# A two-layer graph attention kernel: two units of each pass moved into the idle score buffer, and the last XORs of a pass moved up

**Profiler page.** One profiled execution on the slowest core, in us unless ns is written; L12 is line 12 of the kernel. 1 busy time (PEld: TensorE's weight loads), 2 busy tenths in 40 slices (PEclk: granted clock), 3 DMA queues, 4 the chain that ended last, 5 costly groups with the idle time before them and its releaser, 6 DMA issues.

```text
span 722.7 us, 22925 instructions
## 1 busy us (share of the span) xinstructions
PE 621.5 (86%) x9998; PEld 538.1 (74%) x9998; DVE 559.2 (77%) x1035; ACT 518.8 (72%) x479; POOL 139.0 (19%) x158
## 2 busy tenths in 40 slices
PE   0899999999999943999998999989999989999940
PEld 0775666666666623998997998989999989989940
DVE  5894666664655455879979979979969989889978
ACT  1783655455454347999889898898898898898711
POOL 0000010100001110320411312202203203204592
PEclk9999999999999965899999999998999999999985
DMA  7873899999887023891991984954956937929912
GB/s 244 321 285 117 329 384 337 370 347 374 335 334 292 17 73 90 163 187 49 197 200 27 199 190 78 199 137 79 199 136 129 195 91 141 202 78 193 208 51 78
DMA packets 34784, 138.32 MB, mean 191 GB/s; under 512 B 3840, under 2 KB 12928, under 8 KB 25216
## 3 DMA queue, kind: packets, MB, share of 16 engines
q0 software_dynamic: 13824, 50.34, 37.4%
q1 hardware_dynamic: 20000, 86.19, 31.4%
q10 hardware_dynamic: 864, 0.36, 0.2%
HBM read 82.28 MB, written 4.26 MB: 120 GB/s over the span
## 4 chain that ended last, share of the span: by engine, by line
PE 58%; ACT 16%; DVE 13%; issue 6%; DMA 6%; SPq 0%; ACTq 0%; DVEq 0%
PE ps L1396 28%; PE ps L1319 23%; ACT arena_a L684 9%; ACT arena_b L684 5%; DMA arena_a<-adjT 5%; PE ps L1277 4%; PE ps L1261 2%; DVE arena_b L1041 2%; DVE arena_a L1032 2%; DVE arena_a L1023 1%; DMA arena_b<-in_x_dram 1%; PE ps L1255 1%; DVE arena_a L780 1%; DVE arena_b L1053 0%; DVE hx L1222 0%
## 5 line engine op out<-in xcount | busy, mean ns | idle before, releaser
L1396 PE MATMUL ps<-arena_b,arena_a 128*128 128x99 bf16 x6144 | 296.0, 209 | 31.5 <-DVE arena_a L1032 16.5
L1396 PEld LDWEIGHTS ps<-arena_b,arena_a 128*128 128x128 fp8e4 x6144 | 283.2, 98 | 38.5 <-issue 30.2
L684 ACT ACTIVATE arena_a<-arena_a,nsj 128x2048 int8<-128x2048 f32 x136 | 264.0, 1994 | 30.6 <-PE ps L1396 29.4
L1319 PE MATMUL ps<-arena_b,adjT 128*128 128x388 bf16 x1024 | 174.4, 327 | 1.5 <-DVE arena_b L834 1.5
L1319 PEld LDWEIGHTS ps<-arena_b,adjT 128*128 128x128 fp8e4 x1024 | 99.0, 97 | 67.8 <-issue 1.8
L1032 DVE TENSOR_TENSOR arena_a<-arena_a,adjT 128x1024 uint32<-128x1024 uint32 x96 | 114.5, 1218 | 37.6 <-ACT arena_a L684 37.4
L536 POOL DMA_DIRECT2D arena_a<-adjT x80 | 77.3, 972 | 280.7 <-PE ps L1396 280.7
L570 ACT ACTIVATE adjT<-ps 128x1024 uint16<-128x1024 uint16 x64 | 62.3, 1019 | 81.1 <-PE ps L1277 81.0
L1396 PE MATMUL ps<-arena_b 128*128 128x99 bf16 x2048 | 104.8, 211 | 13.0 <-DVE arena_b L1041 12.3
L1396 PEld LDWEIGHTS ps<-arena_b 128*128 128x128 fp8e4 x2048 | 98.1, 100 | 14.2 <-DVE arena_b L1041 13.2
L684 ACT ACTIVATE arena_b<-arena_a,nsj 128x2048 int8<-128x2048 f32 x48 | 93.2, 1993 | 6.3 <-PE ps L1396 6.3
(11 more groups left out here) (161 smaller groups left out, 468.9 us busy)
## 6 DMA issues: line engine op xcount, KB each, us to landing
arena_a<-in_adj_dram SPq DMA_DIRECT2D x64, 1024.0 KB, 6.9
arena_a<-adjT POOLq DMA_DIRECT2D x80, 512.0 KB, 6.8
arena_a<-si_rows SPq DMA_DIRECT2D x8, 1024.0 KB, 7.1
arena_b<-adjT POOLq DMA_DIRECT2D x16, 512.0 KB, 8.4
arena_b<-in_x_dram SPq DMA_DIRECT2D x4, 512.0 KB, 7.3
arena_b<-in_x_dram SPq DMA_DIRECT2D x16, 128.0 KB, 5.0
x_rows<-arena_b SPq DMA_DIRECT2D x16, 128.0 KB, 2.4
arena_a<-x_rows SPq DMA_DIRECT2D x2, 1024.0 KB, 7.8
```

Of the source, the lines that this page charges most:

```text
L684: last = nc.scalar.activation(unit_i8[slot(u)][:, :, p], srow[g], ACT.Sign, scale=-1.0, bias=nsj[:, h, jj * 4 + 2 * k + p:jj * 4 + 2 * k + ...
L1319: last = nc.tensor.matmul(ps_l0[s % 2][B % 2], adj_f8[:, J // 2, B * P:(B + 1) * P, J % 2], v0[:, J, :], start=(J == 0), stop=(J == NB - 1))
L1396: return nc.tensor.matmul(ps_acc[:, n // 2, at:at + W1], unit_f8[slot(u)][:, n * P:(n + 1) * P, p], v1[:, group].rearrange("q s c -> q (s ...
```

**Old kernel.**

- median of 3 runs: 726.64 us (726.03 to 729.93)
- profiled execution, its own time: 724.6 us
- its span: 722.7 us
- TensorE busy (matmul): 621.5 us, 86%
- VectorE busy: 559.2 us, 77%
- ScalarE busy: 518.8 us, 72%
- mean granted TensorE clock: 0.955

**Computes.**

```python
def reference(x, adj, ...):              # x: 4096 x 128, adj: 4096 x 4096 of 0/1
    h = relu(layernorm(x));  x = x + L0_gnn(h, adj, ...)
    h = relu(layernorm(x));  x = x + L1_gnn(h, adj, ...)
    return x

def L1_gnn(x, adj, W, a, gamma, beta):   # 4 heads of 32 columns
    h = (x @ W).reshape(N, H, D)
    si, sj = einsum('nhd,d->nh', h, a1), einsum('nhd,d->nh', h, a2)
    e = si[:, :, None] + sj.T[None, :, :]
    e = where(e > 0, e, 0.2 * e)
    e = where(adj > 0, e, -9e15)
    attn = softmax(e, axis=-1)
    return layernorm(einsum('nhm,mhd->nhd', attn, h)) * gamma + beta
```

**Patch.** Units 0 and 1 of a pass are held in the score buffer that this pass does not read (slots 8 to 11, two for each parity); the other 14 units of a pass go round the ring of eight. So a score row is loaded later, when the far matrix of unit 1 of the pass before has been used, and the compare of unit 0 waits until all compares of the pass before have read their row. On VectorE the second half's compare of a unit stands directly ahead of its AND; the XOR of unit 13 follows the pass's last AND, those of units 14 and 15 follow the first AND of the next pass, and the sums follow the first AND of the pair after, ahead of the second. Value-chunk steps of the first two pairs move behind the sums.

```diff
@@ buffers
+        units += [arena_a[:, n * 4096:(n + 1) * 4096] for n in range(4)]
...
-        rest_in = [sem(f"rest_in{n}") for n in range(RING)]
+        rest_in = [sem(f"rest_in{n}") for n in range(RING + 4)]
...
         def slot(u):
-            return u % RING
+            w, n = u // NU, u % NU
+            return RING + 2 * (1 - w % 2) + n if n < 2 else (w * (NU - 2) + n - 2) % RING

         def user_before(u):
-            return u - RING if u >= RING else None
+            place = u // NU * (NU - 2) + u % NU - 2 - RING
+            return None if u % NU < 2 or place < 0 else place // (NU - 2) * NU + place % (NU - 2) + 2
@@ sync
-                rows(0, g)
+                if g == 0:
+                    rows(0, g)
...
-            with sp.Fori(1, HEADS) as h:
-                for g in range(2):
-                    wait_value(sp, cmp_act, h * (2 * NU) + (g + 1 - 2) * NU)
-                    wait_value(sp, cmp_dve, h * (2 * DVE_CMPS) + (g + 1 - 2) * DVE_CMPS)
-                    rows(h, g)
+            for w in range(1, 2 * HEADS):
+                sp.wait_ge(cmp_act, (w - 1) * NU)
+                sp.wait_ge(cmp_dve, (w - 1) * DVE_CMPS)
+                sp.wait_ge(rest_used, (w - 1) * NU + 2 + 2)
+                rows(w // 2, w % 2)
+            sp.wait_ge(rest_used, (2 * HEADS - 1) * NU + 2 + 2)
@@ scalar, compare_unit
-                if u == 6:
+                if u % NU == 0 and u > 0:
+                    act.wait_ge(cmp_act, u)
+                    act.wait_ge(cmp_dve, u // NU * DVE_CMPS)
+                if u == 8:
@@ vector, pair
-                if at == 3:
+                if at == 4:
...
-                for k in range(2):
+                def take(k):
                     if 2 * jj + k in DVE_UNITS:
                         compare_second(h, g, jj, k)
+                    keep_near(h, g, jj, k)
+                def low(at): ...            # v1_low of V1_STARTS[at], if there
+                def first_rest(at): ...     # v1_first_rest, likewise
+                def product(at): ...        # v1_product, likewise
+                take(0)
+                if before and jj == 0:
+                    flip_far(*before, NU - 2)
+                    flip_far(*before, NU - 1)
                 if before and jj == 1:
-                    flip_far(*before, NU - 1)
-                keep_near(h, g, jj, 0)
-                if before and jj == 0:
-                    flip_far(*before, NU - 3)
+                    sums(*before)
+                    first_rest(at - 2)
+                    product(at - 1)
...
-                keep_near(h, g, jj, 1)
-                if before and jj == 0:
-                    flip_far(*before, NU - 2)
-                if before and jj == 1:
-                    sums(*before)
-                if jj > 1 and 2 * jj - 4 < NU - 3:
+                take(1)
+                if jj == PAIRS - 1:
+                    flip_far(h, g, NU - 4)
+                    flip_far(h, g, NU - 3)
+                elif jj == 2:
+                    for n in range(4):
+                        flip_far(h, g, n)
+                elif jj > 3:
                     flip_far(h, g, 2 * jj - 4)
                     flip_far(h, g, 2 * jj - 3)
                 if before and jj == 2:
+                    low(at - 5)
+                    product(at - 1)
                     fin_near(*before)
...
-                if at - 2 in V1_STARTS:
-                    v1_first_rest(dve, *V1_STARTS[at - 2])
+                if not before or jj != 1:
+                    first_rest(at - 2)
...
-                if at - 4 in V1_STARTS:
-                    v1_low(dve, *V1_STARTS[at - 4])
-                if at in V1_STARTS:
-                    v1_product(dve, *V1_STARTS[at])
+                if not before or jj != 1:
+                    low(at - 4)
+                if not before or jj > 1:
+                    product(at)
@@ vector, after the last pass
-            flip_far(H, 1, NU - 3)
             flip_far(H, 1, NU - 2)
             flip_far(H, 1, NU - 1)
```

More of the change, by code:

```diff
@@ L1123, in pair, with low, first_rest, product @@
                     dve.wait_ge(srow_in[g], h * 16 + 16)
-                if at == 3:
+                if at == 4:
                     for n in range(2):
                         dve.wait_ge(x1_stored[n], 16 * (NT // 2))
-                for k in range(2):
+                def take(k):
                     if 2 * jj + k in DVE_UNITS:
                         compare_second(h, g, jj, k)
+                    keep_near(h, g, jj, k)
+                def low(at):
+                    if at in V1_STARTS:
+                        v1_low(dve, *V1_STARTS[at])
+                def first_rest(at):
+                    if at in V1_STARTS:
+                        v1_first_rest(dve, *V1_STARTS[at])
+                def product(at):
+                    if at in V1_STARTS:
+                        v1_product(dve, *V1_STARTS[at])
+                take(0)
+                if before and jj == 0:
+                    flip_far(*before, NU - 2)
+                    flip_far(*before, NU - 1)
                 if before and jj == 1:
-                    flip_far(*before, NU - 1)
-                keep_near(h, g, jj, 0)
-                if before and jj == 0:
-                    flip_far(*before, NU - 3)
+                    sums(*before)
+                    first_rest(at - 2)
+                    product(at - 1)
                 if before and jj == 3:
```

**Effect.** Run time went up by 0.6%.

The changed kernel took 731.76 us (median of 20 runs) against 726.0 us before (20 runs): a ratio of 1.006, interval 1.0035 to 1.0085. It became slower by about 0.6%, where a gain of 0.8% was forecast.

What follows compares the result with a forecast made beforehand. The prediction took TensorE as the limit, stopped at pass ends by waits for VectorE's XORs (12.3 us); 5.4 us at value-chunk boundaries and about 1.5 us of lost rate made about -6.5 us: 720.5 us, range 712 to 728.

Steps and rivals of the forecast that it cites:

- the sum: Over the seven pass boundaries: 5.4 us plus about 1.5 us gained, nothing for four boundaries, little for slots; about -6.5 us.
- the gap at the boundary goes and reappears at the bank sums: At a pass's end, TensorE's wait for XORs goes; the gap moves to the bank sums, behind unit 2's AND.
- the 2.9 that were forecast: At the boundary shown, bank sums start near 487.6 in place of 490.45, 2.9 us earlier.
- The size of this gain, -6.5 us: Whole kernel: the forecast saving from the boundary waits and TensorE's lost rate, about -6.5 us.
- its two terms, 5.4 and 1.5: 1.8 us for each boundary with value chunks, 5.4 us; half of TensorE's lost rate, about 1.5 us.
- The lost rate: Behind the boundary gap TensorE's matmuls run slower, about 2.5 us lost; half of the lost rate, about 1.5 us, counted.
- The four boundaries without value chunks: Pass boundaries where TensorE waits some 0.6 us each for XORs; the forecast gave them no gain.
- three times 3.3: The three boundaries with value chunks hold about 10 us of TensorE's 12.3 us wait for XORs.
- two more slots in the ring add little: ScalarE's buffers: two more slots bring little, as ScalarE runs without a wait through the boundary.
- The strongest way to the other side: At boundaries, compare of unit 15 delays unit 0 and ANDs starve TensorE: 733 us; slower was given 0.13.
- Its first half: VectorE's compare of unit 15, now behind an AND, holds unit 0 back by 0.7 us.
- Its second half: ANDs behind the sums starve TensorE at all seven boundaries, some 1 us more than saved, its rate falling each time.

**Why the prediction was wrong.**

The prediction gave 720.5 us, 0.8% faster; the kernel took 731.76 us, 0.6% slower. The main cause: two parts of the change which the sum counted as nothing, or only as a risk, cost more than its good part gives. The later load of the score row costs about 12 us (with the new order of XORs, sums and value chunks, but the buffers and the place of the compares as before, the ratio is 0.979 with the row loaded at the head of the pass and 0.996 with the row late). VectorE's compares, put right ahead of their own ANDs, cost about 12 us more (1.006 with them there, 0.990 with both compares of a pair ahead of its first AND again). The new order of XORs, sums and value chunks alone is a gain of 2.1%, about 15 us. As a sum of differences of ratios, in us of 726: -15.2 for the order, +12.3 for the late row, -4.5 for the slots beside it (overlapping intervals), +11.8 for the compares: +4.4 us, the ratio of 1.006. Such a sum closes by its making, and the shares depend on the order of the steps: with the ring of before the same place of the compares costs 1.2% (0.979 to 0.991), and behind such compares the slots with the late row cost 1.5% (0.991 to 1.006).

Point by point:

- That the gap at the boundary goes and reappears at the bank sums was right. TensorE's wait for XORs fell from 12.3 us to none, and 4.5 us of waits for the sums appeared. At the boundary shown the sums came 1.8 us earlier and not the 2.9 that were forecast, behind a unit 0 that was 1.71 us late on ScalarE. The loss of TensorE's rate there went too: the 64 matmuls at the end of the pass took 3.01 us, where they took 5.49 behind the gap.
- The size of this gain, -6.5 us, was too small (its two terms, 5.4 and 1.5, add up to 6.9): with the buffers, row loads and compares of before it measured 710.7 us, 15 us under. The lost rate was put at 1.5 us; in the trace of the kernel before, the granted clock is 0.50 from 487.6 to 494.4 us and from 593.4 to 596.8 us, an estimated 5.1 us lost, and with the order alone it is 1.00 from 300 to 687 us. The four boundaries without value chunks were given nothing, though TensorE waited 3.5 us there for XORs; at the other three it waited 2.18, 3.35 and 3.35 us, not three times 3.3. The pair of moves matters: with the XORs alone moved the kernel took 724.1 us, a ratio of 0.998 with 1 inside its interval, and TensorE then waited 8.6 us for the sums; with the sums put behind the AND of unit 3 again in the changed kernel it took 740.76 us.
- The step that failed first was "two more slots in the ring add little". They do not only add two buffers. They hold the score buffer until far into the pass, so the next row's 1 MB can't be loaded around the boundary, where the DMA engines were busy for 0.25 to 0.35 of the time, and is loaded where they were at 1.05, full with far adds. With the late load alone the adds took 7.9 and 10.6 us to land in place of 7.0 and 7.2, the row 10.4 in place of 7.7, and TensorE did 108.7 us of work in place of 114.5 in four stretches of 30 us. The Trainium skill, page "DMA: Bandwidth & Descriptors", section "Issuing engines are not separate DMA queues", says that transfers started by different engines run on the same 16 DMA engines and interleave; the trace agrees, as the row of SyncE's queue slowed the adds of GpSimd's by 0.9 to 3.4 us.
- The compares were a risk in the text and not a term of the sum. Unit 0's wait on ScalarE for the compare of unit 15 was put at 0.7 us a boundary; it came to 8.3 us over the seven boundaries, 1.2 us each. With only that compare moved ahead the kernel took 726.87 us, a ratio of 0.999 in place of 1.006, so it is worth about 5 us. The other eight compares of a pass cost the other 6.5 us. The prediction left this step out altogether. What fits in the trace: an AND that waits for the compare just ahead of it starts 1.39 us after it, one that does not, 1.20 us, and 72 times 0.19 us is 13.7 us of VectorE's time. A part may be TensorE's rate: in all four kernels with these eight compares right ahead of their ANDs the granted clock is at 0.50 or 0.51 for some 3.4 us of the first pass (an estimated 1.7 us lost), behind a wait of 1.8 to 2.0 us for a value chunk; in none of the other five does it fall there. No run parts the two.
- The strongest way to the other side was named with a time of 733 us, close to what was measured, but half by another mechanism; that it came close is luck. Its first half, unit 15's compare, is shown. Its second half, ANDs starved because they stand behind the sums, with TensorE's rate falling, is not: the waits for ANDs are there (13.1 us), yet with the sums moved back the time rises by 1.4%, and the granted clock is 1.00 from 318 to 690 us, over all seven boundaries.

**What to carry to other kernels.**

A buffer that is idle for the compute is not free if its next load has to move: look at how full the DMA engines are at the old and at the new place of that load before the slots are counted as a gain. When two operations of one engine depend on each other, put an independent one between them; an order that looks shorter, operation right ahead of its user, costs a little each time, and more where another engine waits for the first of them. And a large change is best priced by its parts: here one part alone was worth 2.1%, and two others took it back.

**What the runs showed of the hardware.**

- A wait on the operation directly ahead on VectorE is not free: 1.39 us from start to start of compare and AND, against 1.20 us where the AND does not need that compare (medians of 72 and of 56 such neighbours). The Trainium skill, page "VectorE: DVE Perf Modes", section "The DRAIN you can't avoid", tells of eight copies that took the same time with a semaphore behind each and behind the last alone; here, where an operation waits for its neighbour's result, the measured 0.19 us decides.
- DMA transfers into a full stretch slow each other in both directions: the 1 MB row took 10.4 us in place of 7.7, the 512 KB adds 7.9 and 10.6 in place of 7.0 and 7.2, with 253 GB/s moved at the same busy share as 197 GB/s without the row.
- In the kernel before, a gap of 3.35 us in TensorE's work was followed by 64 matmuls in 5.49 us at a granted clock of 0.50, the lower of its two levels; in the changed kernel the same 64 matmuls followed without a gap, at 1.00, and took 3.01 us. The length of the last gap alone does not tell: with the XORs alone moved, two waits of 2.61 us passed at 1.00, while a wait of 2.0 us in the changed kernel's first pass was followed by 3.4 us at 0.51.
